# Cross attention: four heads' maxima turned in one matmul, masking by GpSimd, outputs applied two chunks at a time

**Trace summary.** One profiled execution on the slowest core, in us unless ns is written; L12 is line 12 of the kernel. 1 busy time (PEld: TensorE's weight loads), 2 busy tenths in 40 slices (PEclk: granted clock), 3 DMA queues, 4 the chain that ended last, 5 costly groups with the idle time before them and its releaser, 6 DMA issues. The chain is left out here.

```text
span 3280.1 us, 101588 instructions
## 1 busy us (share of the span) xinstructions
PE 3030.1 (92%) x36269; PEld 2087.1 (64%) x36288; DVE 2286.1 (70%) x3920; ACT 1707.7 (52%) x3314; POOL 1403.3 (43%) x2163
## 2 busy tenths in 40 slices
PE   6999799989979999997999799999999999999798
PEld 5777455555545565555777567777777777777455
DVE  4666687888874555554555578888888888887466
ACT  3555465556531111111555367777777777777443
POOL 3444576677650000000434444544445444453465
PEclk9999799999989999997999899999999999999899
DMA  5000277777762000005100057777777777775010
GB/s 129 0 0 1 74 198 202 200 192 202 203 187 81 13 13 13 8 7 119 27 0 0 3 133 179 180 171 177 180 173 176 180 174 172 180 180 128 31 51 30
DMA packets 207303, 358.20 MB, mean 109 GB/s; under 512 B 36472, under 2 KB 162600, under 8 KB 199500
## 3 DMA queue, kind: packets, MB, share of 16 engines
q1 hardware_dynamic: 205884, 355.48, 44.4%
q10 hardware_dynamic: 1296, 1.12, 0.1%
HBM read 264.72 MB, written 85.07 MB: 107 GB/s over the span
## 5 line engine op out<-in xcount | busy, mean ns | idle before, releaser
L2788 DVE TENSOR_REDUCE cross_part_max<-cross_max_ps 100x2 f32<-100x960 f32 (+1 forms) x768 | 867.8, 1158 | 155.9 <-PE cross_max_ps L2691 89.7
L2601 ACT ACTIVATE cross_probs<-cross_prob_ps 124x400 f32<-124x400 f32 x1536 | 735.8, 504 | 255.3 <-PE cross_prob_ps L2706 228.1
L2706 PE MATMUL cross_prob_ps<-cross_query_op,cross_key_op 99*128 99x100 bf16 x6144 | 545.2, 209 | 6.8 <-ACT cross_probs L2601 1.6
L2706 PEld LDWEIGHTS cross_prob_ps<-cross_query_op,cross_key_op 99*128 99x128 bf16 x6144 | 376.0, 97 | 219.0 <-ACT cross_probs L2601 107.3
L2687 PE MATMUL cross_max_ps<-cross_key_op,cross_query_op 96*100 96x480 bf16 (+1 forms) x1536 | 463.6, 374 | 2.2 <-DVE cross_part_max L2788 2.1
L2722 PE MATMUL cross_out_ps<-cross_probs,cross_values 120*32 120x100 f32 x12288 | 344.6, 252 | 19.2 <-ACT cross_out_t L2608 16.1
L1059 ACT ACTIVATE moe_tanh_g<-moe_gate_ps 128x512 f32<-128x512 f32 (+1 forms) x112 | 61.8, 552 | 464.5 <-PE moe_up_ps L1112 464.5
L2722 PEld LDWEIGHTS cross_out_ps<-cross_probs,cross_values 120*32 120x32 f32 x12288 | 260.1, 110 | 52.3 <-issue 22.4
L774 DVE TENSOR_REDUCE attn_row_max<-attn_score_ps 100x8 f32<-100x800 f32 x128 | 127.1, 993 | 200.6 <-PE attn_score_ps L614 198.7
L1936 POOL TENSOR_TENSOR memory_parts<-memory_rest,memory_zeros 128x1464 bf16<-128x1464 f32 x63 | 166.6, 2644 | 189.5 <-DVE memory_rest L2172 189.5
L1046 POOL TENSOR_TENSOR moe_rstd<-moe_var_eps,shared_minus_half 128x4 f32<-128x4 f32 x7 | 7.1, 1010 | 536.5 <-DVE moe_var_eps L1264 536.5
(11 more groups left out here) (258 smaller groups left out, 6173.3 us busy)
## 6 DMA issues: line engine op xcount, KB each, us to landing
cross_key_op<-key_parts SPq DMA_DIRECT2D x384, 183.0 KB, 2.8
key_parts<-memory_parts SPq DMA_DIRECT2D x567, 122.0 KB
cross_key_op<-key_parts SPq DMA_DIRECT2D x384, 122.0 KB, 2.7
memory_keys<-in_ctx SPq DMA_DIRECT2D x32, 1320.0 KB
cross_keys<-in_ctx SPq DMA_DIRECT2D x32, 1320.0 KB
cross_key_op<-key_parts SPq DMA_DIRECT2D x384, 61.0 KB, 3.3
memory_keys<-in_ctx SPq DMA_DIRECT2D x32, 124.0 KB
cross_keys<-in_ctx SPq DMA_DIRECT2D x32, 124.0 KB
```

The costliest lines, as they stand in the source:

```text
L2601: nc.scalar.activation(probs[:, (CHUNKS * g + c) % 2, i, :], prob_ps[0:LAST, i % 2, 0:FOUR_Q], ACT.Exp, scale=SCALE).then_inc(probs_ready, 1)
L2706: last = nc.tensor.matmul(target, key_op[g][:, c, i, n * TILE:n * TILE + FULL], query_op[:, FOUR * g + i, :], start=(t < TILES - 1), stop= ...
L2788: nc.vector.tensor_reduce(part_max[:, h:h + 2, c], max_ps[0:SEQ, 2 * pair:2 * pair + 2, 0:chunk_width(c)], AX.X, ALU.max).then_inc(max_tak ...
```

**Timings so far.**

| | before |
|---|---|
| median of 3 runs | 3279.97 us (3279.86 to 3283.99) |
| profiled execution | 3281.82 us, span 3280.1 us |
| TensorE clock granted over the span | 0.967 |
| 2400 to 2450 us (inside the cross attention): PE / PEld busy | 49.34 / 37.16 of 50 us |
| the same stretch: DVE / ACT / POOL busy | 42.70 / 37.55 / 22.55 us |
| the same stretch: granted clock, DMA share | 1.00, 0.82 |

**Task.**

```python
# q: (32, 100, 256)   k = v: (32, 1444, 256)   16 heads of 16
scores = einsum('bhqd,bhkd->bhqk', qh, kh) / sqrt(16)
qi = arange(100)[:, None] + (1444 - 100)
ki = arange(1444)[None, :]
scores = where(ki <= qi, scores, -10000.0)
attn = softmax(scores, axis=-1)
out = einsum('bhqk,bhkd->bhqd', attn, vh)
x = layernorm(x + out)
```

**Modification.** Minus the maxima of a group are laid out as 12 columns at the end of a zeroed block of 108 and turned by one transpose into 12 rows; the copy spreads them over the four heads, and ones in the key operand are set only in the three rows of their own head. The mask matmul of the exponent scores is gone; GpSimd's `affine_select` zeroes the hidden probabilities of a group's last chunk instead. The mask matmul of the maximum scores covers 99 columns, not 124. Apply is issued in every second chunk, for the chunks three and two before, and the probabilities have four buffers, not two. ACT copies the outputs of the row before one chunk later.

```diff
-        neg_parts = mem.sbuf("neg_parts", [SEQ, HEADS, 3], BF16)
+        neg_parts = mem.sbuf("neg_parts", [SEQ, GROUPS, ROWS], BF16)
-        probs = mem.sbuf("probs", [LAST, 2, FOUR, FOUR_Q])
+        probs = mem.sbuf("probs", [LAST, SLOTS, FOUR, FOUR_Q])
...
+                def mask_probs(r, g):
+                    view = probs[:, (CHUNKS * g + CHUNKS - 1) % SLOTS, :, HIDES_AT // TILE * SEQ:FOUR_Q]
+                    nc.gpsimd.affine_select(out=view, in_=view, compare_op=ALU.is_ge, fill=0.0, base=REACH,
+                                            pattern=[[0, FOUR], [1, SEQ]], channel_multiplier=-1).then_inc(masked, 1)
...
                     nc.scalar.activation(query_op[NEG_ROW:ROWS, FOUR * g:FOUR * (g + 1), :],
-                                         turn_ps[:, :].bitcast(BF16)[NEG_ROW:ROWS, 0:FOUR * SEQ]
-                                         .rearrange("r (h q) -> r h q", h=FOUR), ACT.Copy).then_inc(turn_free, 1)
+                                         turn_ps[:, :].bitcast(BF16)[NEG_ROW:ROWS, 0:SEQ].unsqueeze(1)
+                                         .to_broadcast([NEG_ROWS, FOUR, SEQ]), ACT.Copy).then_inc(turn_free, 1)
...
-                            if (g, c) == (0, 0) and (not number(b) or b >= 1):
+                            if (g, c) == (0, 1) and (not number(b) or b >= 1):
                                 copy_out(b - 1)
...
-                    for i in range(FOUR):
-                        last = nc.tensor.transpose(bank[NEG_ROW:ROWS, i * SEQ:(i + 1) * SEQ],
-                                                   neg_parts[:, FOUR * g + i, :], ident_bf[0:SEQ, 0:SEQ])
-                    last.then_inc(neg_turned, 1)
+                    nc.tensor.transpose(bank[0:ROWS, 0:SEQ], neg_parts[:, g, :],
+                                        ident_bf[0:SEQ, 0:SEQ]).then_inc(neg_turned, 1)
...
-                            last = nc.tensor.matmul(max_ps[0:SEQ, 2 * pair + i, HIDES_AT:LAST_CHUNK],
-                                                    ident_bf[0:SEQ, 0:SEQ], hides_q[:, :], start=False, stop=True)
+                            last = nc.tensor.matmul(max_ps[0:SEQ, 2 * pair + i, HIDES_AT + REACH + 1:LAST_CHUNK],
+                                                    ident_bf[0:SEQ, 0:SEQ], hides_q[:, REACH + 1:LAST], start=False,
+                                                    stop=True)
...
-                        if t == TILES - 1:
-                            nc.tensor.matmul(target, ident_bf[0:LAST, 0:FULL], hides_bf[:, :], start=True, stop=False)
...
                 def apply_before(b, g, c):
 
-                    if c:
-                        apply(b, g, c - 1)
-                    elif g:
-                        apply(b, g - 1, CHUNKS - 1)
-                    elif not number(b) or b >= 1:
-                        apply(b - 1, GROUPS - 1, CHUNKS - 1)
+
+                    at = CHUNKS * g + c
+                    if at % 2:
+                        for back in (3, 2):
+                            if at >= back:
+                                apply(b, (at - back) // CHUNKS, (at - back) % CHUNKS)
+                            elif not number(b) or b >= 1:
+                                apply(b - 1, GROUPS - 1, CHUNKS + at - back)
```

More of the change, by code:

```diff
@@ L83, in __call__, with settle @@
         instruction.then_inc(self.sem, 1)
+        self.engine.wait_ge(self.sem, self.origin + self.n)
+    def settle(self):
+        self.n += 1
         self.engine.wait_ge(self.sem, self.origin + self.n)
@@ L174 @@
     PART_RUNS = ((0, 3), (3, 2), (5, 1))
-    CONSTANTS = 9
+    NEG_ROWS = 3 * FOUR
+    CONSTANTS = 10
     def __init__(self, nc, stack, x_tokens, ctx, parts_dram):
@@ L179, in __init__ @@
         self.x_tokens, self.ctx, self.parts_dram = x_tokens, ctx, parts_dram
-        groups, chunks, rows, value = HEADS // FOUR, CHUNKS, self.STACK + 3, HD + 1
+        groups, chunks, rows, value = HEADS // FOUR, CHUNKS, self.STACK + self.NEG_ROWS, HD + 1
         self.keys = [self.sbuf(f"keys{p}", [LAST, TILES, DIM]) for p in range(2)]
@@ L185, in __init__ @@
         self.hides = self.sbuf("hides", [LAST, SEQ])
-        self.hides_bf = self.sbuf("hides_bf", [LAST, SEQ], BF16)
         self.hides_q = self.sbuf("hides_q", [SEQ, LAST], BF16)
@@ L189, in __init__ @@
         self.zeros = self.sbuf("zeros", [128, 1])
-        self.ones = self.sbuf("ones", [rows - self.STACK, FOUR * CHUNK_COLUMNS], BF16)
+        self.ones = self.sbuf("ones", [self.NEG_ROWS, FOUR, CHUNK_COLUMNS], BF16)
         self.cleared = self.sem("cleared")
@@ L203, in clear_small @@
                                         base=reach, pattern=[[1, SEQ]], channel_multiplier=-1))
-        cleared(nc.gpsimd.tensor_scalar(self.hides_bf[:, :], self.hides[:, :], NEG, None, ALU.mult))
         cleared(nc.gpsimd.memset(self.hides_q[:, :], 0.0))
@@ L213, in clear_ones @@
     def clear_ones(self, pool):
-        self.nc.gpsimd.memset(self.ones[:, :], 1.0).then_inc(self.cleared, 1)
+        nc, cleared = self.nc, Chain(pool, self.cleared)
+        cleared.begin(self.CONSTANTS - 3)
+        cleared(nc.gpsimd.memset(self.ones[:, :, :], 1.0))
+        cleared(nc.gpsimd.affine_select(out=self.ones[:, :, :], in_=self.ones[:, :, :], compare_op=ALU.is_ge, fill=0.0,
+                                        base=0, pattern=[[-3, FOUR], [0, CHUNK_COLUMNS]], channel_multiplier=1))
+        cleared(nc.gpsimd.affine_select(out=self.ones[:, :, :], in_=self.ones[:, :, :], compare_op=ALU.is_ge, fill=0.0,
+                                        base=2, pattern=[[3, FOUR], [0, CHUNK_COLUMNS]], channel_multiplier=-1))
     def clear_values(self, pool):
@@ L229, in load @@
         for g in range(HEADS // FOUR):
-            sp.dma_start(self.key_op[g][self.STACK:self.STACK + 3, :, :, :].rearrange("n c h w -> n c (h w)"),
-                         self.ones[:, :].unsqueeze(1).to_broadcast([3, CHUNKS, FOUR * CHUNK_COLUMNS])
-                         ).then_inc(self.ones_in, 16)
+            sp.dma_start(self.key_op[g][self.STACK:self.STACK + self.NEG_ROWS, :, :, :].rearrange("n c h w -> n c (h w)"),
+                         self.ones[:, :, :].rearrange("n h w -> n (h w)").unsqueeze(1)
+                         .to_broadcast([self.NEG_ROWS, CHUNKS, FOUR * CHUNK_COLUMNS])).then_inc(self.ones_in, 16)
         for p in range(2):
@@ L2271, in cross_attention_pass @@
     STACK = len(PARTS_Q) * HD
-    ROWS = STACK + 3
+    NEG_ROWS = 3 * FOUR
+    ROWS = STACK + NEG_ROWS
+    REACH = CTX - SEQ - (TILES - 1) * TILE
+    SLOTS = 4
     SCALE = float(HD) ** -0.5
@@ L2276, in cross_attention_pass @@
     keys, values, key_op, x_q = opening.keys, opening.values, opening.key_op, opening.x_q
-    hides, hides_bf, hides_q, floor, zeros = opening.hides, opening.hides_bf, opening.hides_q, opening.floor, opening.zeros
+    hides, hides_q, floor, zeros = opening.hides, opening.hides_q, opening.floor, opening.zeros
     keys_in, stacked, x_q_in, ones_in = opening.keys_in, opening.stacked, opening.x_q_in, opening.ones_in
@@ L2384, in cross_attention_pass @@
         neg_ready, neg_parts_ready = mem.sem("neg_ready"), mem.sem("neg_parts_ready")
-        arg_ready, hidden_ready = mem.sem("arg_ready"), mem.sem("hidden_ready")
+        arg_ready, hidden_ready, masked = mem.sem("arg_ready"), mem.sem("hidden_ready"), mem.sem("masked")
         prob_scores, probs_ready, applied = mem.sem("prob_scores"), mem.sem("probs_ready"), mem.sem("applied")
@@ L2499, in add_residual, with exponentials_done, split_neg @@
                     nc.gpsimd.tensor_tensor(out=attn[:, :], in0=attn[:, :], in1=x_res[:, :], op=ALU.add).then_inc(added, 1)
-                def split_neg(r, g):
+                def exponentials_done(r, g):
+                    pool.wait_ge(probs_ready, FOUR * (GROUP_CHUNKS * r + CHUNKS * (g + 1)))
+                def mask_probs(r, g):
+                    view = probs[:, (CHUNKS * g + CHUNKS - 1) % SLOTS, :, HIDES_AT // TILE * SEQ:FOUR_Q]
+                    nc.gpsimd.affine_select(out=view, in_=view, compare_op=ALU.is_ge, fill=0.0, base=REACH,
+                                            pattern=[[0, FOUR], [1, SEQ]], channel_multiplier=-1).then_inc(masked, 1)
+                def split_neg(r, g, mask_of=None):
+                    if mask_of:
+                        exponentials_done(*mask_of)
                     pool.wait_ge(neg_ready, GROUPS * r + g + 1)
@@ L2507, in split_neg @@
                     at = slice(FOUR * g, FOUR * (g + 1))
[L2508 to L2512, removed]
+                    part = neg_parts[:, g, STACK:ROWS].rearrange("q (h n) -> q n h", n=3)
+                    high = plain(part[:, 0], neg_max[:, at])
+                    if mask_of:
+                        high.then_inc(pool_chain_sem, 1)
+                        mask_probs(*mask_of)
+                        chain.settle()
+                    else:
+                        chain(high)
```

(36 more changed lines are left out.)

**After the run.** Change in run time: +1.6%.

The kernel became slower: 3332.11 us median (3330.65 to 3335.15, 4 runs) against 3280.08 us (3279.86 to 3283.99, 4 runs). The ratio is 1.0157, 95% interval 1.0139 to 1.0175. The profiled execution took 3332.97 us, with a span of 3331.0 us and a mean granted TensorE clock of 0.966 (0.967 before). Inside the cross attention the granted clock is 1.00 in both traces, TensorE's upper level of 2.4 GHz, so the clock explains nothing.

The account below looks back on a forecast made before the run. TensorE's stream of issues was taken to bound the kernel. Per row 2.5 us removed less 1.7 us given back left 0.8 us, 26 us over 32 rows, taken as 20 us for VectorE's bursts: 3260 us, range 3228 to 3300.

Parts of the forecast that it names:

- TensorE's issues set the time before: Kernel before: TensorE's stream of issues sets the 35.6 us row, 2.64 us between applies, while ScalarE mostly waits for scores.
- 28 removed matmuls and the narrower mask: On TensorE, per row: 28 fewer weight loads save 1.4 us and the narrower mask perhaps 0.2 us.
- Six double applies: On TensorE: the load after each apply comes 0.15 us late; six double instead of twelve single applies save 0.9 us a row.
- The ring with its exposed copies: Scores and exponentials through two banks: ScalarE idles in double applies, TensorE waits in chunks without apply; 1.7 us a row given back.
- bursts of maxima: On VectorE: maxima now arrive in bursts and may cost a few tenths of a us a row.
- Four copies and the copy of the outputs are exposed: On ScalarE: four units' 0.49 us copies and the outputs' copy, formerly hidden behind an apply, fall in chunks without one.
- GpSimd's mask stays off the path: On GpSimd: the mask is needed over a chunk later and should cost no time, as GpSimd is half idle.
- The other side: Ring through two banks with exposed copies costs some 0.6 us a row beyond the 2.5 us removed: 3299 us; slower, chance 0.22.

**Why the prediction was wrong.**

The main cause of the outcome is the pairing of applies, two back to back in every second chunk instead of one in each: it takes the cover of an apply from five copies of ScalarE a row, and it lets VectorE run dry and then wants maxima faster than VectorE takes them, so that TensorE waits for both. With its buffers and the later copy of the outputs, on the kernel before, it made 3281 us into 3346 us; with the pairing undone, and one copy moved ahead of another, the changed kernel took 3233.54 us and not 3332.11 us. The prediction was 3260 us, faster, with a range of 3228 to 3300 us; measured were 3332 us, outside the range and on the other side.

- **TensorE's issues set the time before, and ScalarE mostly waits.** This held. In 500 us TensorE's loads waited 46.2 us for exponentials, never over 0.4 us at a time. But the 2.64 us from one apply to the next was one short interval; the mean is 35.6 us over twelve, 2.97 us.
- **28 removed matmuls and the narrower mask are worth 1.6 us a row.** In part. Without the pairing the change gained 48 us, 1.5 us a row. But that kernel also copied the outputs later and applied two chunks back: TensorE's idle time before the applies' loads fell from 21.6 us in 14.0 rows to 15.4 us in 14.75, so 0.5 us a row. By this estimate some 1.0 us is left for the matmuls, about two thirds of the term.
- **Six double applies save 0.9 us a row over twelve single ones.** The gap of 0.15 us is still there after each, so half of them did go. But no gain was left at the end: the kernel before with the pairing was 65 us slower. Even when each maximum took only half of its columns, the two stretches of two chunks a row with no exposed copy took 5.40 and 5.44 us paired and 5.44 and 5.42 us unpaired, so the saved 0.15 us of each was used up there (TensorE's loads waited 5.4 us a row for exponentials paired and 2.7 us unpaired).
- **The ring with its exposed copies would give back 1.7 us a row, and bursts of maxima a few tenths.** This step failed, by the size of both terms. The mechanisms were named rightly: ScalarE starved in the double apply, copies exposed after it, maxima in bursts. The pairing cost 98.6 us, net of what it saved, which is 3.1 us a row. The prediction reckoned 1.7 us, a few tenths for VectorE, less 0.9 us: about 1.1 us net.
  - The ring with its copies cost 2.0 us a row net (63.1 us between the paired and the unpaired kernel, both with maxima too short to hold TensorE), where the prediction had 1.7 less 0.9, so 0.8 us. The saved 0.9 us put back, that is some 2.9 us and not 1.7. In those kernels the loss was 0.36 to 0.68 us in each stretch of two chunks that had copies exposed, and nothing in the two that had none: it is the copies, not the ring by itself.
  - VectorE cost 1.1 us a row (35.5 us) and not a few tenths. It was judged by its total, 27.7 of 35.6 us a row, as an engine with room. But the banks hold two pairs of maxima. At one double apply VectorE had stood 1.15 us without scores, and four pairs were wanted within 3.1 us (3.8 us in the kernel before), which take VectorE 4.6 us. In the trace after, TensorE's loads waited 20.6 us for maxima in 13.5 rows, 1.5 us a row, and 35.5 us of the pairing's cost went away when each maximum was cut from 1157 to 657 ns.
- **Four copies and the copy of the outputs are exposed.** It held: with halved maxima the pairing lost time just in the stretches where these five fall. Cutting the copies of queries and of minus the maxima to a quarter of their columns gained 24 us in the paired kernel and 1 us in the unpaired one.
- **GpSimd's mask stays off the path.** It held. The mask takes 542 ns, no wait of TensorE for it is among those listed, and it is in the kernel of 3233.54 us.
- **The other side was given as 3299 us.** It let the ring with its exposed copies cost 3.1 us a row, close to the 2.9 us above. Its time was short by 33 us, about what VectorE's part measured (35.5 us), which that sum leaves out.

The Trainium skill, "PSUM — Partial Sum Buffer", section "Specifications (TRN2)", gives 8 banks of 2 KiB per partition. The kernel takes four for maxima, two for exponent scores and one each for turns and outputs, so by that page no third bank for exponent scores is free. No run here shows it or tried another split.

**What to carry to other kernels.**

Before work on a nearly full engine is put together into longer blocks, see what each short block had been covering. Here an apply in every chunk covered ScalarE's copies and fed VectorE evenly. A double apply of 1.5 us covers the copies ahead of it, but those behind it fall into a chunk in which TensorE has no apply to do meanwhile, and waits. Four buffers behind the exponentials did not change that, while the scores ahead of them still had two banks, and the maxima two pairs of banks. Check every engine by the spacing of its requests inside one period, not by its share of busy time, and compare two kernels at the same place of the period: here the same two chunks of a row took 6.29 us before and 6.33 us after in one place, and 5.51 and 6.13 us in another.

**What was not expected of the hardware.**

Nothing of the chip itself was out of line: the same instructions took the same time in all runs (an exponential 502 to 504 ns, a maximum over the full width 1156 to 1158 ns in the mean), and the granted clock in the stretch stayed at 1.00. What surprised is how little the busy share of an engine says of whether it holds up another. In the changed kernel VectorE is 82% busy (407.56 of 500 us) and halving its largest instruction gained 53 us; with one apply in every chunk it is 88% busy (442.16 us) and the same halving gained 18 us.
